# Loads without a term moved from the first to the third position of the outer product ahead, and one negation half a step later

**Trace summary.** One profiled execution on the slowest core, in us unless ns is written; L12 is line 12 of the kernel. 1 busy time (PEld: TensorE's weight loads), 2 busy tenths in 40 slices (PEclk: granted clock), 3 DMA queues, 4 the chain that ended last, 5 costly groups with the idle time before them and its releaser, 6 DMA issues.

```text
span 2182.4 us, 23183 instructions
## 1 busy us (share of the span) xinstructions
PE 2139.5 (98%) x9408; PEld 1768.1 (81%) x9408; DVE 1778.9 (82%) x1344; ACT 1139.2 (52%) x1123; POOL 171.3 (8%) x214
## 2 busy tenths in 40 slices
PE   7997999999999999999999999999999999999998
PEld 6885888888888888888888878888888887888886
DVE  7786889888868978988778889889777878988985
ACT  4563454565656554345575645556544454444542
POOL 0010000110100010000000101000010010000110
PEclk9998999999999999999999999999999999999999
DMA  9999565998998999677795999878785599688886
GB/s 343 308 298 321 174 178 178 297 292 290 276 333 248 310 306 290 212 235 237 221 307 152 311 364 245 263 214 242 246 232 173 157 310 292 185 207 234 231 208 142
DMA packets 73578, 548.90 MB, mean 252 GB/s; under 512 B 8768, under 2 KB 8768, under 8 KB 10304
## 3 DMA queue, kind: packets, MB, share of 16 engines
q0 software_dynamic: 30240, 220.21, 46.2%
q1 hardware_dynamic: 42656, 326.13, 37.9%
q10 hardware_dynamic: 576, 1.07, 0.2%
HBM read 408.97 MB, written 188.74 MB: 274 GB/s over the span
## 4 chain that ended last, share of the span: by engine, by line
PE 88%; DMA 6%; DVE 4%; issue 1%; ACT 0%; SPq 0%; DVEq 0%; POOL 0%; POOLq 0%; ACTq 0%
PE ps L763 29%; PE ps L764 29%; PE ps L765 29%; DMA w_raw<-w_pre 2%; DMA a_raw<-xT 1%; DMA f_sum<-a_raw 1%; DVE w_lo L653 1%; DMA w_raw<-w_dec 1%; DMA w_raw<-w_enc 1%; DVE a_lo L645 1%; DVE quarter L722 1%; DVE a_raw L676 1%; DVE w_raw L690 1%; DVE a_raw L674 0%; ACT w_raw L616 0%
## 5 line engine op out<-in xcount | busy, mean ns | idle before, releaser
L763 PE MATMUL ps<-a_hi,w_hi 128*128 128x512 f32 x3136 | 1222.7, 390 | 32.7 <-DVE w_lo L653 28.9
L764 PE MATMUL ps<-a_lo,w_hi 128*128 128x512 f32 x3136 | 1221.5, 389 | 0.0
L765 PE MATMUL ps<-a_hi,w_lo 128*128 128x512 f32 x3136 | 1221.4, 389 | 0.0
L578 ACT ACTIVATE a_hi<-a_raw 128x1024 fp32r<-128x1024 f32 x392 | 414.8, 1058 | 699.8 <-PE ps L765 678.6
L645 DVE TENSOR_TENSOR a_lo<-a_raw,a_hi 128x1024 fp32r<-128x1024 f32 x392 | 478.6, 1221 | 317.1 <-ACT a_hi L578 317.0
L763 PEld LDWEIGHTS ps<-a_hi,w_hi 128*128 128x128 f32 x3136 | 589.7, 188 | 158.9 <-issue 36.6
L765 PEld LDWEIGHTS ps<-a_hi,w_lo 128*128 128x128 f32 x3136 | 589.6, 188 | 122.8
L764 PEld LDWEIGHTS ps<-a_lo,w_hi 128*128 128x128 f32 x3136 | 589.7, 188 | 122.1
L653 DVE TENSOR_TENSOR w_lo<-w_raw,w_hi 128x1024 fp32r<-128x1024 f32 x392 | 478.3, 1220 | 21.2 <-ACT w_hi L583 21.2
L583 ACT ACTIVATE w_hi<-w_raw 128x1024 fp32r<-128x1024 f32 x392 | 410.3, 1047 | 144.2 <-DVE w_raw L697 50.5
L722 DVE TENSOR_TENSOR quarter<-ps,quarter 128x1024 f32<-128x1024 f32 x328 | 389.4, 1219 | 35.2 <-PE ps L765 35.2
(11 more groups left out here) (26 smaller groups left out, 282.7 us busy)
## 6 DMA issues: line engine op xcount, KB each, us to landing
w_raw<-w_dec SPq DMA_DIRECT2D x48, 1024.0 KB, 13.7
w_raw<-w_enc SPq DMA_DIRECT2D x47, 1024.0 KB, 13.6
a_raw<-f_raw SPq DMA_DIRECT2D x40, 1024.0 KB, 8.6
f_raw<-quarter SPq DMA_DIRECT2D x32, 1024.0 KB, 13.1
a_raw<-xT SPq DMA_DIRECT2D x31, 1024.0 KB, 11.3
x_hat<-quarter POOLq DMA_DIRECT2D x30, 1024.0 KB, 14.4
a_raw<-x_sum SPq DMA_DIRECT2D x24, 1024.0 KB, 7.9
w_raw<-w_enc POOLq DMA_DIRECT2D x24, 1024.0 KB, 11.7
```

The lines of the kernel that those rows point to most:

```text
L578: act.activation(a_hi[:, r, :], slot(0, u, A_OF[pos])[:, cols], ACT.Copy).then_inc(a_hi_made, 1)
L763: pe.matmul(bank, w_hi[:, r, w], a_hi[:, r, x], start=start, stop=False, skip_group_check=True)
L764: pe.matmul(bank, w_hi[:, r, w], a_lo[:, r, x], start=False, stop=False, skip_group_check=True)
L765: last = pe.matmul(bank, w_lo[:, r, w], a_hi[:, r, x], start=False, stop=stop, skip_group_check=True)
```

**Starting point.**

| what | us |
|---|---|
| median of 3 runs | 2185.52 (2182.53 to 2190.49) |
| the profiled execution, its own time | 2184.25 |
| its span in the trace | 2182.4 |
| TensorE (PE) busy | 2139.5, 98% |
| VectorE (DVE) busy | 1778.9, 82% |
| ScalarE (ACT) busy | 1139.2, 52% |
| DMA, mean over the span | 252 GB/s |

**Task.**

```python
B, L, D, F = (1024, 2, 1024, 4096)            # r_x has 2048 rows
f = jax.nn.relu(jnp.einsum('bld,ldf->bf', x, W_enc) + b_enc)
x_hat = jnp.einsum('bf,lfd->bld', f, W_dec) + b_dec
```

**Patch.** SyncE's loads of the 11 blocks of both sides and of W's 12 block of the next outer stood all three at position 0. Now those with a second term stay there, and those without one are issued at position 2 of the same outer, ahead of that position's stores and copies. ScalarE negates the A21 block half a step later: between the two halves of position 4, where it was after both halves of position 3.

```diff
-NEG_AT = {(0, "11"): (-1, 2), (1, "11"): (-1, 3), (1, "12"): (-1, 4), (0, "21"): (-1, 6),
+NEG_AT = {(0, "11"): (-1, 2), (1, "11"): (-1, 3), (1, "12"): (-1, 4), (0, "21"): (-1, 7),
           (0, "12"): (-1, 8), (1, "22"): (-1, 9), (0, "22"): (-1, 10), (1, "21"): (-1, 11)}
...
+            def load_first(u, chained):
+
+                for side, b in ((0, "11"), (1, "11"), (1, "12")):
+                    if u < OUTERS and bool(recipe(u, side)[1][2]) == chained:
+                        load(u, side, b)
...
                     if u >= 1 and v < OUTERS:
                         sp.wait_ge(a_split, chunks(u - 1, 6))
                         sp.wait_ge(w_split, chunks(u - 1, 6))
-                    load(v, 0, "11")
-                    load(v, 1, "11")
-                    load(v, 1, "12")
+                    load_first(v, True)
+                if pos == 2:
+                    load_first(v, False)
```

**After the run.** New time over old: 1.0077, so slower.

The kernel after took 2201.09 us (median of 6 runs, 2198.55 to 2206.77), the kernel before 2183.98 us (6 runs): a ratio of 1.0077, with a 95% interval of 1.006 to 1.0095. It is slower by 17 us. The profiled executions have spans of 2200.3 and 2182.4 us, 17.9 us apart.

What follows compares the result with a forecast made beforehand. TensorE was taken to set the time, busy for 2139.50 of 2182 us. The terms summed to 0 to 3 us less, 1 likeliest; the forecast was 2184 us, in a range of 2173 to 2194.

Steps and rivals of the forecast that it cites:

- a moved block is needed long after, has nothing chained to it, and so makes no new wait: Moved loads: needed seven positions, some 76 us, after the old place, keeping over 50 us; no new wait expected.
- the sum: Total expected effect of the change on the kernel's time: 0 to 3 us less, 1 us likeliest.
- where no store's wait stands between the two places, SyncE runs ahead and only the order changes: SyncE's queue: without a store's wait between, a move by two positions, 10.9 us each at most, changes only the order.
- one load moved out of the crowded stretch around the first hole of TensorE (165 to 195 us) gives 0 to 3 us: The a_raw load at 157.06 falls behind two loads and two stores: about 3 us of 36.41, counted as 1 us.
- the queues stay full meanwhile: Crowded stretch at 165 to 195 us: queues stay full despite the moved load, so 1 us is counted, not 3.
- this hole was the only one left: TensorE's 42.5 us not busy: 10.8 at the start, 9.8 at the end, one hole of 14.7 between 165 and 195.
- ScalarE's negation of the A21 block half a step later stays off the path: A21's negation 5.5 us later spares ScalarE some waiting, but nothing of that is on TensorE's path.
- The way to a slower time that was named: A21's term, begun 5.5 us later, blocks VectorE's splits; two holes grow 5.5 us each: about 2197 us.

**Why the prediction was wrong.**

The main cause: at the start of the second pass, near 575 us, three loads of 1 MB that used to be issued 26 to 27 us ahead of a store of a finished block are now issued 6 to 9 us ahead of it, on SyncE's queue, when the DMA engines are full (a DMA share of 1.03). The store lands in 31.4 us where it took 12.6. ScalarE has to overwrite the buffer that the store reads, waits 16.6 us for it, and its splits of the operands wait with it; TensorE idles for 10.1 us and then runs for 4 us at the lower of its two clock levels (a granted clock of 0.50, 1.2 GHz), which costs 2 us more. The same thing at the start of the third pass, near 1150 us, costs 2.4 us. Moving the first three loads alone, out of forty, cost 13.3 us (2197.11 against 2183.8). Putting them and their like at the start of the third pass back brought the kernel to 2185.7, and leaving them late but issuing the store ahead of them brought it to 2184.81, against 2184.16 for the kernel before.

The prediction was 2184 us, in a range of 2173 to 2194, and the time was 2201.09. Point by point:

- **That a moved block is needed long after, has nothing chained to it, and so makes no new wait.** This is the step that failed: new waits stood in the sum at nothing, and they cost 12.5 us of idle time and 2 us of slow clock. It asked only who waits for the moved blocks, and of those it was right: the three loads landed 35 to 50 us before the first split of one of them (at 645.0 us). The two new holes of TensorE, 10.1 us up to 620.9 and 2.4 us up to 1158.7, both follow a store that was issued right behind the moved loads. Here the price of the issues was paid by what stood behind them in the queue: the three loads landed at 594.9, 602.5 and 609.9 us and the store at 613.1. The store had only 3.0 us of slack in the kernel before (landed at 592.8, buffer wanted at 595.76), which could be read from its trace.
- **That where no store's wait stands between the two places, SyncE runs ahead and only the order changes.** At the place that mattered the waits of two stores did stand between, and the loads went out 19.5 us later (572.5 us against 553.0). And the order, which was taken to be harmless, decided: with the loads later still, but behind the third store and not ahead of it, that store landed in 13.7 us and the loss was gone.
- **That one load moved out of the crowded stretch around the first hole of TensorE (165 to 195 us) gives 0 to 3 us.** It gave nothing that can be seen. The hole was 14.7 us before and 17.0 after, and the DMA on GpSimd's queue that adds a second term, and ends it, took 38.33 us and not less than the 36.41 of before. What was said beside it, that the queues stay full meanwhile, held (a DMA share of 1.02 both times). That this hole was the only one left was not exact: 42.5 us of idle time less 10.8, 9.8 and 14.7 leave 7.2 us of short waits, which no step rested on.
- **That ScalarE's negation of the A21 block half a step later stays off the path.** It held: moved alone it gave 2185.49 us, a ratio of 1.0005 (0.9995 to 1.0014).
- **The way to a slower time that was named**, A21's second term landing late at about 2197 us, came near in size (it was 2201.09) but is not what happened; with the negation as before and the loads moved the kernel still took 2199.36 us.

The Trainium skill, "DMA: Bandwidth & Descriptors", section "Queues, rings and completion order", says that each DMA engine takes the descriptors of one issuing engine's row in the order of their ring, and alternates between rows. The runs agree with the first: a store issued by SyncE behind three of its own loads landed 3.2 us after the last of them, 31.4 us after its issue, and with the store ahead of them it took 13.7 us. No run here shows the second.

Left open: why the first hole, near 180 us, is 17.0 us in some profiled runs and 14.5 to 15.7 in others. It was 14.7 in the kernel before, 14.9 with three loads moved, 15.7 with all forty moved, 17.0 with the negation moved alone and with both moved, and 14.5 and 15.0 with both moved but the loads at the starts of the second and third pass put back, or issued behind the store. With one profile of each, neither part of the change can be named for it. The 1.0 us of idle time of TensorE near 1375 us, which the kernel before does not have there, was not followed up by a run of its own and is unexplained.

**What to carry to other kernels.**

When a prefetch is moved to a later place in a queue's program, look not only at when its data are needed, but at what now stands right behind it. A store whose buffer is about to be overwritten is a consumer too, and its slack is its landing time set against the start of the first instruction that writes the buffer. Here a load with much slack belonged behind a store with 3 us, and swapping the two in the program was enough (2184.81 us against 2201.09): issued behind the store, the three loads had landed by 612 us, still 20 us before the first split of one of them at 631.7.

**What the runs showed that was not expected.**

- With the DMA engines equally full, a store's landing time went by its place in SyncE's queue: 12.6 us in the kernel before, 13.7 with the three loads right behind it, 31.4 with them (3 MB) right ahead of it, all at a DMA share of 1.02 to 1.03 from 573 to 613 us. How long it takes on idle engines, no run shows. The three loads landed 7.6 and 7.4 us apart, so by estimate SyncE's queue moved some 140 GB/s (1.05 MB / 7.5 us), about half of the 299 GB/s that the core's DMA engines moved in that stretch.
- What of ScalarE's wait for the store does not reach TensorE was the same in both new holes: 16.6 us against 10.1, and 8.9 against 2.4. So 6.5 us each time seem to be covered by what is already split and in the rings.
- After the hole of 10.1 us the granted clock was 0.50 for 4.1 us and 0.98 in the next 5 us; after the one of 2.4 us it stayed at 1.00 (1150 to 1200 us).
- A wait for several semaphores can be put down to the wrong one. ScalarE's wait of 8.9 us at the start of the third pass is listed for TensorE in the trace of the kernel after, and, as 9.1 us, for the store in that of the kernel with the loads moved and the negation as before; the store's landing at 1150.9 us, where ScalarE's wait ended, settles it.
